# Graph attention on one core: a 64-slot gather ring for the third layer, with row numbers two groups ahead

**Profile.** The page is one execution under the profiler, slowest core; times in us unless marked ns, Lnnn a source line. Parts: engine busy times, 40 slices in busy tenths (PEclk is TensorE's granted clock), DMA queues, the critical chain, the costliest instruction groups (busy, mean ns, idle before and its releaser), DMA issues. The chain is left out here.

```text
span 5252.2 us, 119019 instructions
## 1 busy us (share of the span) xinstructions
PE 4159.8 (79%) x31866; PEld 3390.9 (65%) x31867; DVE 3247.2 (62%) x8293; ACT 1253.9 (24%) x4250; POOL 2696.0 (51%) x2965
## 2 busy tenths in 40 slices
PE   3689999999999896999999999988456666666666
PEld 2577777777777676787777787866344444444443
DVE  4546666666666753666666666676466666666666
ACT  1422222222222352222222222224000000000003
POOL 2645555555555114555555555533555655555550
PEclk9899999999999998999999999999788777877888
DMA  2333333333333123333333333325333433333333
GB/s 66 116 83 100 98 101 101 98 101 97 101 101 97 47 68 93 99 99 100 98 101 101 98 101 96 102 83 171 101 104 104 110 107 106 105 107 108 105 99 98
DMA packets 333893, 520.97 MB, mean 99 GB/s; under 512 B 152888, under 2 KB 219618, under 8 KB 333810
## 3 DMA queue, kind: packets, MB, share of 16 engines
q0 software_dynamic: 120320, 338.39, 23.7%
q1 hardware_dynamic: 213489, 181.58, 12.2%
HBM read 484.14 MB, written 35.46 MB: 99 GB/s over the span
## 5 line engine op out<-in xcount | busy, mean ns | idle before, releaser
L640 POOL DMA_INDIRECT gathered<-table,idx x2496 | 2503.6, 1003 | 1964.5 <-POOLq L351 1276.1
L1048 PE MATMUL pS<-gathered,Dm 128*128 128x264 f32 x4992 | 1740.8, 434 | 324.3 <-DVE gathered L1385 209.5
L1364 DVE TENSOR_TENSOR acc_mem<-acc_mem,pS 128x264 f32 x2496 | 1058.1, 424 | 528.2 <-PE pS L1048 160.3
L1002 PE MATMUL pL<-reluT,attpad 128*128 128x128 f32 x6656 | 1058.8, 282 | 242.4 <-ACT reluT L792 134.5
L1048 PEld LDWEIGHTS pS<-gathered,Dm 128*128 128x128 f32 x4992 | 824.8, 207 | 403.2 <-DVE gathered L1385 244.6
L792 ACT ACTIVATE reluT<-pZ 128x256 f32<-128x256 f32 x1664 | 627.1, 383 | 1906.4 <-PE pZ L997 1417.0
L1002 PEld LDWEIGHTS pL<-reluT,attpad 128*128 128x128 f32 x6656 | 889.0, 194 | 294.4 <-ACT reluT L792 144.5
L991 PE MATMUL pZ<-DT,x 128*128 128x128 bf16 x9984 | 1044.0, 220 | 8.9 <-DVE DT L1329 8.9
L991 PEld LDWEIGHTS pZ<-DT,x 128*128 x9984 | 857.7, 99 | 296.3 <-issue 22.5
L997 PE MATMUL pZ<-ident,gathered 128*128 128x128 f32 x3328 | 935.7, 281 | 9.1 <-DMA gathered<-table,idx 9.0
L1385 DVE TENSOR_TENSOR gathered<-gathered 128x512 f32<-128x512 f32 x1248 | 856.6, 687 | 0.0
(11 more groups left out here) (207 smaller groups left out, 3401.1 us busy)
## 6 DMA issues: line engine op xcount, KB each, us to landing
DT<-rel_dram SPq DMA_DIRECT2D x156, 512.0 KB
gathered<-table,idx POOLq DMA_INDIRECT x2496
flags<-flag_dram SPq DMA_DIRECT2D x832, 32.0 KB
span_row<-flag_dram SPq DMA_DIRECT2D x1664, 0.1 KB
table<-xls SPq DMA_DIRECT2D x147, 132.0 KB, 1.9
gathered<-table SPq DMA_DIRECT2D x98, 132.0 KB, 2.1
gathered<-in_x SPq DMA_DIRECT2D x98, 128.0 KB, 2.1
hx_dram<-gathered SPq DMA_DIRECT2D x49, 128.0 KB, 1.7
```

The lines of the kernel that those rows point to most:

```text
L640: nc.gpsimd.indirect_dma_start(out=G[:, b, i, :], out_offset=None, in_=tab[l], in_offset=bass.IndirectOffsetOnAxis(ap=idx[:, b, i:i + 1], ...
L1002: nc.tensor.matmul(pL[:, 0:P], attpad[:, q, GI - 1 - i:9 * GI - 1 - i], reluT[:, i % 4, q * P:(q + 1) * P], start=(i == 0 and q == 0), sto ...
L1048: nc.tensor.matmul(pS[:, i % 4, 0:ROW], Dm[:, i % 8, :], G[:, at[0], at[1], :], start=True, stop=True).then_inc(seg_done, 1)
L1364: link(v.tensor_tensor(acc_at(n), acc_at(n), pS[:, n % 4, 0:ROW], ALU.add))
```

**Timings so far.**

| what | value |
|---|---|
| time, median of 3 runs | 5248.02 us (5243.41 to 5254.73) |
| the profiled execution | 5254.04 us, its span 5252.2 us |
| TensorE matmul busy | 4159.8 us (79%) |
| VectorE busy | 3247.2 us (62%) |
| ScalarE busy | 1253.9 us (24%) |
| GpSimd busy | 2696.0 us (51%) |
| DMA moved | 520.97 MB, 99 GB/s |

**Reference program.**

```python
def _gatv2_layer(x, src, dst, n, Wl, Wr, att, b):          # H, C = 4, 64; twice
    xl = (x @ Wl).reshape(n, H, C)
    xr = (x @ Wr).reshape(n, H, C)
    e = jax.nn.leaky_relu(xl[src] + xr[dst], NEG_SLOPE)
    logits = jnp.einsum('ehc,hc->eh', e, att)
    m = jax.ops.segment_max(logits, dst, num_segments=n)
    ex = jnp.exp(logits - m[dst])
    denom = jax.ops.segment_sum(ex, dst, num_segments=n)
    alpha = ex / (denom[dst] + 1e-16)
    out = jax.ops.segment_sum(xl[src] * alpha[:, :, None], dst, num_segments=n)
    return out.reshape(n, H * C) + b

def _L1_gnn_ref(h, W, a, src, dst):                        # 8 heads of 32
    Wh = jnp.einsum('nf,hfd->hnd', h, W)
    s1 = jnp.einsum('hnd,hd->hn', Wh, a[:, :D])
    s2 = jnp.einsum('hnd,hd->hn', Wh, a[:, D:])
    e = jax.nn.leaky_relu(s1[:, src] + s2[:, dst], ALPHA)
    seg_max = jax.vmap(lambda x: jax.ops.segment_max(x, dst, num_segments=N))(e)
    ex = jnp.exp(e - seg_max[:, dst])
    denom = jax.vmap(lambda x: jax.ops.segment_sum(x, dst, num_segments=N))(ex)
    msg = (ex / denom[:, dst])[:, :, None] * Wh[:, src]
    return jax.vmap(lambda m: jax.ops.segment_sum(m, dst, num_segments=N))(msg)  # then heads side by side
```

**Modification.** In the third layer alone the ring has 64 slots (four groups). The two new groups' slots, `G2`, lie in the memory of `x3` behind what the third layer uses of it (`s3`); `reluT`, which only the first two layers use, is moved into the tail of the same memory. The row numbers have four buffers, and in the third layer those of group g+2 are loaded where those of group g were. All 16 gathers of a group count up one semaphore, and ScalarE waits for it once instead of for 16 semaphores. GpSimd starts with 8 more credits of four slots. The third layer's loops take four groups a turn; in all layers three groups now stand before the loop. The `body` functions get the group's place in the ring (`turn`) and its turn (`n`).

```diff
@@ -57,7 +57,7 @@
     CB, CS = cut(CHUNKS)
-    assert NG % 2 == 0 and NG >= 4 and N % P and TILES >= 4
+    assert NG % 4 == 0 and NG >= 8 and N % P and TILES >= 4
     FB = 4
@@ -79,8 +79,12 @@
-        x3 = sb("x3", [P, TILES, 3, D], BF16)
-        s3 = x3[:].rearrange("p t s c -> p (t s c)")[:, 0:TILES * 3 * WIN].rearrange("p (t s c) -> p t s c", t=TILES, s=3)
+        X_WORDS, S_WORDS = TILES * 3 * D // 2, (TILES * 3 * WIN + 1) // 2
+        x_mem = sb("x_mem", [P, max(X_WORDS + 4 * D, S_WORDS + 2 * GI * ROW)])
+        x3 = x_mem[:, 0:X_WORDS].bitcast(BF16).rearrange("p (t s c) -> p t s c", t=TILES, s=3)
+        s3 = x_mem[:, 0:X_WORDS].bitcast(BF16)[:, 0:TILES * 3 * WIN].rearrange("p (t s c) -> p t s c", t=TILES, s=3)
+        reluT = x_mem[:, X_WORDS:X_WORDS + 4 * D].rearrange("p (i c) -> p i c", i=4)
+        G2 = x_mem[:, S_WORDS:S_WORDS + 2 * GI * ROW].rearrange("p (b i r) -> p b i r", b=2, i=GI)
         scratch_words = 23 * NB * P // 2 + max(ITEMS, P) + 3 * 64
@@ -96,12 +100,11 @@
-        idx = sb("idx", [P, 2, GI], I32)
+        idx = sb("idx", [P, 4, GI], I32)
         DT = sb("DT", [P, 2, GI * P], BF16)
...
         s_all = Dm[:].rearrange("p n e -> p (n e)")[:, 0:8 * TILES].rearrange("p (t h) -> p t h", h=8)
-        reluT = sb("reluT", [P, 4, D])
         flags = sb("flags", [P, 2, 4, P])
@@ -262,7 +265,7 @@
-        idx_in = [sem(f"idx_in{b}") for b in range(2)]
+        idx_in = [sem(f"idx_in{b}") for b in range(4)]
         relb_in = [sem(f"relb_in{b}") for b in range(2)]
@@ -324,25 +327,35 @@
-            body(0, 0, True, False, False)
-            body(0, 1, True, True, False)
-            body(1, 0, True, True, True)
+            ring = 4 if l == 2 else 2
+            ahead = 3
+            def group(j, k, first, second, late):
+                body(j * (ring // 2) + k // 2, k % 2, first, second, late, k % ring, j + k // ring)
+            for k in range(ahead):
+                group(0, k, True, k >= 1, k >= 2)
             before = state()
             eng.addr_align(256, max_nops=0)
-            with eng.Fori(1, NG // 2 - 1) as j:
-                body(j, 1, True, True, True)
-                body(j + 1, 0, True, True, True)
+            turns = (NG - 1 - ahead) // ring
+            with eng.Fori(0, turns) as j:
+                for k in range(ring):
+                    group(j, ahead + k, True, True, True)
             assert state() == before
-            body(NG // 2 - 1, 1, True, True, True)
-            body(NG // 2, 0, False, True, True)
-            body(NG // 2, 1, False, False, True)
-        def weighed(i, b, second, late):
+            for k in range(ahead + turns * ring, NG):
+                group(0, k, True, True, True)
+            group(0, NG, False, True, True)
+            group(0, NG + 1, False, False, True)
+        def ring(l, r):
+            return G[:, r % 2] if l < 2 or r % 4 < 2 else G2[:, r % 4 - 2]
+        def weighed(i, r, second, late):
             if i < GI // 2:
-                return (b, i + GI // 2) if late else None
-            return (1 - b, i - GI // 2) if second else None
+                return (r - 2, i + GI // 2) if late else None
+            return (r - 1, i - GI // 2) if second else None
@@ -490,13 +503,20 @@
-                def body(gh, b):
+                def numbers(g, k):
+                    sp.dma_start(idx[:, k, :], idx_dram[bass.ds(g, 1)].rearrange("o p i -> p (o i)")).then_inc(idx_in[k], 16)
+                def body(gh, b, k=None):
                     G1 = gh * 2 + (b + l * NG)
...
                         take(sp, (dt_free, 1))
-                    sp.dma_start(idx[:, b, :], idx_dram[bass.ds(gh * 2 + b, 1)].rearrange("o p i -> p (o i)")).then_inc(idx_in[b], 16)
+                    if l < 2:
+                        numbers(gh * 2 + b, b)
+                    elif k is not None:
+                        numbers(gh * 2 + (b + 2), k)
                     sp.dma_start(DT[:, b, :], rel_dram[bass.ds(k0, GI), :].rearrange("k e -> (k e)").partition_broadcast(P)).then_inc(relb_in[b], 16)
@@ -511,14 +531,24 @@
-                body(0, 0)
-                body(0, 1)
+                if l == 2:
+                    for k in range(2):
+                        numbers(k, k)
+                for b in range(2):
+                    body(0, b, 2 + b)
                 if l < 2:
...
                 sp.addr_align(256, max_nops=0)
-                with sp.Fori(1, NG // 2) as j:
-                    body(j, 0)
-                    body(j, 1)
+                if l < 2:
+                    with sp.Fori(1, NG // 2) as j:
+                        body(j, 0)
+                        body(j, 1)
+                else:
+                    with sp.Fori(0, (NG - 4) // 4) as j:
+                        for k in range(4):
+                            body(j * 2 + (1 + k // 2), k % 2, k)
+                    for b in range(2):
+                        body(NG // 2 - 1, b)
@@ -628,9 +658,9 @@
-                nc.gpsimd.sem_inc(slots_free, (2 * GI, 2 * GI - 7, 1)[l])
-                def body(gh, b):
+                nc.gpsimd.sem_inc(slots_free, (2 * GI, 2 * GI - 7, 1 + 2 * GI // 4)[l])
+                def body(b):
                     pool.wait_ge(idx_in[b], 16)
@@ -638,12 +668,13 @@
                         nc.gpsimd.indirect_dma_start(
-                            out=G[:, b, i, :], out_offset=None, in_=tab[l],
-                            in_offset=bass.IndirectOffsetOnAxis(ap=idx[:, b, i:i + 1], axis=0)).then_inc(landed[b][i], 16)
+                            out=ring(l, b)[:, i, :], out_offset=None, in_=tab[l],
+                            in_offset=bass.IndirectOffsetOnAxis(ap=idx[:, b, i:i + 1], axis=0)).then_inc(landed[b][i] if l < 2 else landed[0][b], 16)
                 pool.addr_align(256, max_nops=0)
-                with pool.Fori(0, NG // 2) as j:
-                    body(j, 0)
-                    body(j, 1)
+                depth = 4 if l == 2 else 2
+                with pool.Fori(0, NG // depth):
+                    for b in range(depth):
+                        body(b)
@@ -770,19 +801,17 @@
-                    nc.scalar.activation(per_h(lin, 8), G[:, r, :, D:ROW], ACT.Copy).then_inc(lin_ready, 1)
+                    nc.scalar.activation(per_h(lin, 8), ring(l, r)[:, :, D:ROW], ACT.Copy).then_inc(lin_ready, 1)
...
-                def body(gh, b, first, second, late):
+                def body(gh, b, first, second, late, turn, n):
                     c = 1 - b
...
                         if second and i == 0 and l == 2:
-                            before = landed_need(l, gh if b == 1 else gh - 1)
-                            before = before if static(before) else act.snap(before)
-                            for n in range(GI):
-                                act.wait_ge(landed[c][n], before)
-                            linear(c)
+                            before = GI * 16 * (n + (1 if turn else 0)) + NG * 16
+                            act.wait_ge(landed[0][(turn - 1) % 4], before if static(before) else act.snap(before))
+                            linear(turn - 1)
                         if second and i == 0:
@@ -800,7 +829,7 @@
                             act.wait_ge(dif_turned, up(dif_turned))
-                            nc.scalar.activation(G[:, c, :, D:D + H], per_h(pM[:, P:2 * P], H), ACT.Exp).then_inc(ex_ready, 1)
+                            nc.scalar.activation(ring(l, turn - 1)[:, :, D:D + H], per_h(pM[:, P:2 * P], H), ACT.Exp).then_inc(ex_ready, 1)
                             nc.scalar.activation(me[:], pM[:, 0:P], ACT.Copy).then_inc(m_ready, 1)
@@ -810,7 +839,7 @@
                     if first and l < 2:
-                        linear(b)
+                        linear(turn)
                     if b == 0 or not second:
@@ -1041,11 +1070,11 @@
                                 nc.tensor.matmul(pM[:, 264:264 + H], ones_row[:], fr[:, 2, 0:H], start=True, stop=True).then_inc(fx_spread, 1)
-                        at = weighed(i, b, second, late)
+                        at = weighed(i, turn, second, late)
                         if at:
...
                                 pe.wait_ge(wg_done, up(wg_done))
-                            nc.tensor.matmul(pS[:, i % 4, 0:ROW], Dm[:, i % 8, :], G[:, at[0], at[1], :], start=True, stop=True).then_inc(seg_done, 1)
+                            nc.tensor.matmul(pS[:, i % 4, 0:ROW], Dm[:, i % 8, :], ring(l, at[0])[:, at[1], :], start=True, stop=True).then_inc(seg_done, 1)
                         if first and i % 4 == 3 and i + 1 < GI:
@@ -1372,7 +1401,7 @@
                                 v.memset(end_row[:], -BIG).then_inc(edge_done, 1)
-                        at = weighed(2 * s, b, second, late)
+                        at = weighed(2 * s, turn, second, late)
                         if at:
@@ -1380,7 +1409,7 @@
                                 dve.wait_ge(ex_ready, up(ex_ready))
-                            two = G[:, at[0], at[1]:at[1] + 2, :]
```

(3 more changed lines are left out.)

**Predicted.** No engine was taken as full; a loop of waits paces the third layer's 27.9 us groups. The ring's 1.2 us a group over 52 groups, 62 us, gave 5185 us, 8 times in 10 between 5010 and 5265.

**After the run.** The edit hardly moved the run time (+0.32%).

The changed kernel takes 5265.81 us (median of 11 runs, 5254.38 to 5275.12) against 5247.7 us: a ratio of 1.0032, 95% interval 1.0021 to 1.0042. It is 18 us slower where 62 us less were forecast.

What follows compares the result with a forecast made beforehand.

Steps and rivals of the forecast that it cites:

- the landings: Third layer's edge part: ACT waits 303.5 us for landings, 7.1 us a group; little of it lies on the path.
- GpSimd's for free slots: Third layer's edge part: POOL waits 324.8 us for free slots, 7.6 us a group; little of it on the path.
- the term of the ring: Third layer's groups: the decoupled ring gives 1.2 us a group, guessed from one group's slack; 62 us over 52 groups.
- the sum: Third layer's edge part: 1.2 us a group over 52 groups, 62 us or 1.2% less; nothing more counted on.
- the hole that nothing explained: PE waits 172.6 us, 4.0 us a group, for carries from ACT's row ends, after a remote wait not tied to gathers.
- closing 4.0 us a group: If PE's wait for the carries closed, 209 us more would go, about 4977 us; not counted on.
- The route to slower: Four-group loops and bunched gathers stretch ACT's remote waits by 1 us a group, nothing gained: 5300 us; slower 0.16.

Runs made afterwards that it cites:

- run 64: Not a run's label but a verb: the change against the kernel before lets GpSimd run 64 gathers ahead, 32 before; 5265.81 us, ratio 1.0032.

**Why the prediction was wrong.**

**What decided the time.** The change lets GpSimd run 64 gathers ahead (32 before), and it does so at once: at the start of the third layer it issues 64 in a row at 1.25 us each. Beside such a run, completions of TensorE reach the engine that waits for them late; such a gap, from the end of the matmul's record to the start of the step that needs it, is called a hold here. The copy of the first group's logits starts 49.6 us after the end recorded for its matmul, against 23.3 us with a burst of 32, and the next step waits 15.9 us more. At group 4 the changed kernel is 42.4 us behind the one before, counted from the first gather of the layer. Of that the 47 groups that follow bring back 22 us (27.4 us a group for 27.9). What is left, 20 us, is the loss in these two traces; the medians give 18. With the further credits alone taken away, that is with GpSimd only 32 gathers ahead and all the other code of the change kept, the kernel took 0.999 of the time before (0.9979 to 1.0001): the credits are the whole cause, and the larger loops, the 57 more code packets and the early row numbers are not.

**Right: the landings were nearly off the path.** The prediction took two waits for almost worthless, ScalarE's for landings and GpSimd's for free slots, 7 us a group each. The wait for landings is gone in the changed kernel, and a group is only 0.5 us shorter. With a break after every fourth gather put into the kernel before, ScalarE waits even longer for landings (375.1 us in 1200, 303.5 before) and the kernel is 2.2% faster. The wait for slots wasn't put to the test by the change: it stayed at 298.9 us of 324.8.

**Wrong in size: the term of the ring.** "1.2 us a group", guessed from the slack in one group, measured 0.5 us, or 22 us where 62 were put down. This alone would have left the kernel faster. The slack between a copy and its matmul says how late the matmul was, not how much time a looser coupling returns.

**Wrong step: the sum priced groups in the steady state alone.** It had no term for the start of the layer, where the runs show 42.4 us lost, though the change gives GpSimd 8 credits of four gathers exactly there. In the trace of the kernel before the first group's logits stand still for 23.3 us beside a burst of 32 gathers; the stretch read (3800 to 5000 us) lay behind it. A look at the first 50 us of the layer would have shown the hold beside the burst, and doubling the burst was in the diff.

**Named, but not followed: the hole that nothing explained.** The prediction saw that TensorE waits 4.0 us a group for the carries (the running maxima that pass from item to item), which come from ScalarE's row ends, and that these wait on something remote (293.5 us in 1200) that it could not tie to the gathers. It is tied to them. In the kernel before it is the same hold in small: the record of the transpose ends at 4509.35, and the row ends start 5.5 us later, just after a run of eight gathers:

```profile
4509.08 0.27 PE L1031 MATMUL pM<-ident,B 128*128 128x128 f32 x1
...
4513.69 0.94 POOL L640 DMA_INDIRECT gathered<-table,idx  x1 [0.30 <-issue]
...
4514.84 0.42 ACT L798 ACTIVATE end_row<-pM 1x128 f32<-1x128 f32 x2 [8.06 <-remote]
```

Counted over 43 groups of the kernel before (3900 to 5100 us) this hold is 4.5 us a group. With a one-column addition and a wait for it after every fourth gather in the same kernel it is 1.2 us, TensorE's wait for the carries falls to 49.7 us in 1200 (172.6 in the stretch that the prediction read), and the time falls by 2.2%. The same break in the changed kernel gives 32.9 us and 2.3%. The price was set too high: closing 4.0 us a group was to give 209 us. The break in the changed kernel brought the wait down to 0.7 us a group, and that gave 106 us in the groups, 2.3 us each, and 119 us in all against the kernel before.

The route to slower that the prediction named was half right. Gathers that bunch up do stretch these waits, but at the start and not by 1 us in every group (5300 us, chance 0.16): further on the hold before the row ends fell, from 4.5 to 3.0 us a group (2.9 with only 32 gathers ahead). The larger loops, named beside them, cost nothing.

**What stays open.** Where in the chip the completion is held isn't shown, nor whether the matmul itself or its signal is late. Moving the burst moves the hold: with the second half of the first burst held back, the first hold was 22.6 us again and two of 5.8 and 24.2 us came in the next group (ratio 1.0025). With the burst cut after 16 the first group's logits had no hold, and later ones of 11.7, 11.8 and 28.3 us came (1.0016). A break every 16 gathers left 44.9 and 21.6 us. Eight additions in one place every 16, with the same mean spacing of 1.47 us as the break every four, left 14.1 and 7.7 us and cost 0.9%; there the waits on something remote moved in part from ScalarE (237 us in 1200, 337 in the kernel before) to VectorE (148.5 us, 16.5 before). So the breaks work by where they lie, and the length of a hold depends on the spacing too; one rule for both was not found. TensorE's wait for the carries alone does not foretell the time: in the same 1200 us it was 28.0 us with the eight additions and 29.5 with the break every four in the changed kernel. Nor was it tried whether a plain pause in place of an addition does the same, whether the other two layers gain from it, or whether a run of 8 is short enough.

**What to carry to other kernels.**

When a change lets a producer run further ahead, price the start of the stage as well as its steady state: here the whole new depth was issued there in one go. Where an engine waits for a matmul long after the matmul's record has ended and a run of gathers is being issued, try to break the run before you deepen the ring; here one tiny instruction with a wait after every fourth gather was worth 2.2%, and twice the slots on top of it nothing that can be measured. A wait on something the profile can't name is not a constant: look for what is always active beside it.

**What the runs showed of the hardware.**

- Beside indirect gathers issued back to back by GpSimd, one every 1.25 us, completions of TensorE reached the waiting engine late: 5.5 us after the recorded end in a group with eight in a row, 23.3 us with 32, 49.6 us with 64. ScalarE is the one that waits in most rows; VectorE waited 11.8 us in one. In 49 us of the longest hold no other engine had an instruction, DMA was busy for 0.41 and the granted clock 0.50, that is 1.2 GHz; TensorE had been idle for 13.3 us ahead of its matmul.
- A hold can outlast the run, or end within it: the 15.9 us one ended at 3758.75, 11 us after the end of the last gather's issue at 3747.65, and the 49.6 us one at 3740.51, with five gathers still to come.
- It isn't special to the third layer. At the second layer's start, in the kernel before, ScalarE's step comes 26.7 us after its matmul's recorded end, beside a burst of 32:

```profile
1980.15 0.42 PE L997 MATMUL pZ<-ident,gathered 128*128 128x128 f32 x1
...
2007.26 0.38 ACT L792 ACTIVATE reluT<-pZ 128x256 f32<-128x256 f32 x1 [29.02 <-remote]
```

- The Trainium skill, "SBUF — State Buffer", section "SBUF: two separate sides", says that TensorE, ScalarE and VectorE's own ports wait for no other engine, and that only a lock between VectorE and GpSimd makes instructions block each other. VectorE had no instruction during the 49 us hold, so that lock is not what held it; which other path is shared no run here shows.
- Loops of four groups reloaded code all through the layer (102 packets for 45, 0.83 MB for 0.36) at no cost that can be measured: the ratio was 0.999 in the kernel that has these loops and only 32 gathers ahead.
